# Post-norm attention layer on 8 cores: the rotary rotation as one map on the queries' weights, and the masks multiplied on VectorE

## The edit

A query is rotated by R_q and a key by R_k, and only their product enters the scores. The product of the two rotations is symmetric and has, for each column, one factor for the column itself and one for its neighbour. It is applied to the query weights alone, by four operations of DVE (`turn_wq`) for each pair of heads; the key weights are only split. `fold` and its chunks leave PE, and with them the four half-weight evictions for each pair. The mask multiplications go from POOL to DVE, at the same place in the order. The weights come from the host in the layout that the projections read. The value weights have one buffer in place of two, the order of the weight events is changed, and at the start the first loads go ahead of the constants.

```diff
-        def fold(ev):
...
-            for i in range(4):
-                kc = 4 * h + i
-                ins = e.matmul(po_[:, i * 128:(i + 1) * 128], raw[n % 2][:, kc * 128:(kc + 1) * 128],
-                               rot[c % 2][:, k * 128:(k + 1) * 128], start=True, stop=True)
-            ins.then_inc(s_pj, 1)
+        def turn_wq(ev):
...
+            for i in range(2):
+                e.tensor_tensor(t4[:, :, :, i], r4[:, :, :, 1 - i],
+                                other[:, :, i].unsqueeze(1).broadcast_to([128, 8, 64]),
+                                op=ALU.mult).then_inc(s_turn, 1)
+            e.wait_ge(s_turn, 4 * c + 2)
+            e.tensor_tensor(r3, r3, own, op=ALU.mult).then_inc(s_turn, 1)
+            e.wait_ge(s_turn, 4 * c + 3)
+            e.tensor_tensor(r, r, turn[:], op=ALU.add).then_inc(s_turn, 1)
...
# ScalarE
+                if kind == "wv" and ev[1] >= 1 and ev[2] == 0:
+                    e.wait_ge(s_pj, PJ["V", ev[1] - 1, 19] + 1)
+                if kind == "wq":
+                    e.wait_ge(s_turn, 4 * ev[1] + 4)
+                else:
+                    e.wait_ge(s_raw[n % 2], 16 * (n // 2 + 1))
+                ident_act(hi, src).then_inc(s_whi, 1)
...
# from gpsimd to vector, otherwise unchanged
+            elif kind == "S" and masked(ev[1]):
+                g = ev[1]
...
+                e.wait_ge(s_exp, g + 1)
+                for st in range(2):
...
+                    m = mask[:, m0:m0 + n].unsqueeze(1).broadcast_to([128, 2, n])
+                    ins = e.tensor_tensor(p, p, m, op=ALU.mult)
+                ins.then_inc(s_mask, 1)
...
# order of the side work
-            if c < NC - 2 and i in (1, 3, 6, 8):
-                h = (1, 3, 6, 8).index(i)
-                side.append((("wk", "wq")[h // 2], c + 2, h % 2))
-            if c in (1, 3) and i in (2, 5):
-                side.append(("wv", (c + 3) // 2, i // 5))
+            if c in (2, 4) and i < 2:
+                side.insert(0, ("wv", c // 2 + 1, i))
+            if c < NC - 2 and i in (5, 7):
+                side.append((("wk", "wq")[i // 7], c + 2, 0))
...
# SyncE, start
-        load_rot(0)
         load_raw(0)
-        for dst, src in ((ident, ident_c), (mask, mask_c), (killb, killb_in), (ceps, ceps_c),
-                         (cs, cs_c), (bcol, bqk)):
+        load_x(0)
+        for dst, src in ((cs, cs_c), (bcol, bqk), (ceps, ceps_c)):
```

More of the change, by code:

```diff
@@ L32, in rope_tables @@
     freqs = np.arange(H, dtype=np.float64)[:, None] * inv[None, :]
[L33 to L43, removed]
+    emb = np.concatenate([freqs, freqs], axis=-1).reshape(-1, 2)
+    ca, sa = np.cos(emb[:, 0]), np.sin(emb[:, 0])
+    cb, sb = np.cos(emb[:, 1]), np.sin(emb[:, 1])
+    own = np.stack([ca * ca + sb * sb, sa * sa + cb * cb], axis=1).reshape(-1)
+    other = np.repeat(sb * cb - sa * ca, 2)
+    return np.stack([own, other]) * 0.125
 def step_of(s):
@@ L79, in attention_order @@
 def attention_order():
-    out = [("wk", 0, 0), ("wk", 0, 1)] + [("x", 0, i) for i in range(4)]
+    out = [("wk", 0, 0)] + [("x", 0, i) for i in range(4)]
     wf = 0
@@ L87, in attention_order @@
         if i == 1:
-            out += [("wq", 0, 0), ("wq", 0, 1)]
+            out.append(("wq", 0, 0))
         if i >= 1:
@@ L135 @@
 ORDER = attention_order()
-CHUNKS = ("wk", "wq", "K", "Q", "V", "wt")
+CHUNKS = ("K", "Q", "V", "wt")
 PJ = {ev: n for n, ev in enumerate([e for e in ORDER if e[0] in CHUNKS])}
@@ L140 @@
 NEARLY = len([ev for ev in ORDER[:ORDER.index(("S", 0))] if ev[0] in CHUNKS])
-RAW = [ev for ev in ORDER if ev[0] == "wv" or (ev[0] in ("wk", "wq") and ev[2] == 1)]
+RAW = [ev for ev in ORDER if ev[0] in ("wk", "wq", "wv")]
 MASKS = {}
@@ L156, in build_nc @@
     xq = dram("xq", [NT * T, D])
-    wk, wq, wvt, wot, wf = [dram(n, [D, D]) for n in ("wk", "wq", "wvt", "wot", "wf")]
-    bqk = dram("bqk", [128, 5 * 8])
+    wk, wq, wot, wf = [dram(n, [D, D]) for n in ("wk", "wq", "wot", "wf")]
+    wvt = dram("wvt", [4 * 128, 8 * 256])
+    bqk = dram("bqk", [128, 4 * 8])
     bo, bf = dram("bo", [1, D]), dram("bf", [1, D])
@@ L163, in build_nc @@
     ctx_scr = [dram("ctx_scr_" + s, [128, 8 * NT * T], BF16, "Internal") for s in ("hi", "lo")]
[L165 to L170, removed]
+    rope = rope_tables()
+    rope_c = nc.inline_tensor(np.ascontiguousarray(
+        rope.reshape(2, NC, 128).transpose(1, 0, 2).reshape(1, NC * 256).astype(np.float32)),
+        "rope_c").ap()
+    cs_c = nc.inline_tensor(np.ascontiguousarray(np.concatenate(
+        [r.reshape(NC, 128).T for r in rope], axis=1).astype(np.float32)), "cs_c").ap()
     ident_c = nc.inline_tensor(np.eye(128, dtype=np.float32), "ident_c").ap()
@@ L204, in build_nc @@
     xl = enter(A, "xl", [128, 8 * TOK], BF16)
-    kqw, vw = [None, None], [None, None]
+    kqw = [None, None]
     def weights(i):
@@ L209, in weights @@
                   for n in ("k", "q")]
-        vw[i] = [enter(A, f"wv_{s}{i}", [128, 8 * 256], BF16) for s in ("hi", "lo")]
     weights(0)
+    vw = [enter(A, f"wv_{s}", [128, 8 * 256], BF16) for s in ("hi", "lo")]
+    turn = enter(A, "turn", [128, D])
+    wfst = [[enter(A, f"wfst_{s}{i}", [128, 512], BF16) for s in ("hi", "lo")] for i in range(2)]
     early = []
@@ L218, in build_nc @@
     ph = [enter(A, f"ph{i}", [128, 1024], BF16) for i in range(NPB)]
[L219 to L222, removed]
     pl = [enter(A, f"pl{i}", [128, 1024], BF16) for i in range(NPB)]
@@ L243, in build_nc @@
     cst = [[enter(A, f"cst_{s}{i}", [128, 256], BF16) for s in ("hi", "lo")] for i in range(2)]
-    rot = [enter(A, f"rot{i}", [128, 256]) for i in range(2)]
+    rope_sb = [enter(A, f"rope{i}", [128, 256]) for i in range(2)]
     mask = enter(A, "mask", [128, 256])
     ones = enter(A, "ones", [128, 64], BF16)
[L247 to L250, removed]
+    cs = enter(A, "cs", [128, 16])
+    bcol = enter(A, "bcol", [128, 32])
+    brot = enter(A, "brot", [128, 8])
+    btmp = enter(A, "btmp", [128, 8])
+    warm = enter(A, "warm", [128, 1])
     wfs = [enter(A, f"wfs{i}", [128, 48]) for i in range(2)]
@@ L305, in build_nc @@
     s_raw = [sem(f"raw_in{i}") for i in range(2)]
-    s_rot = [sem(f"rot_in{i}") for i in range(2)]
+    s_rope = [sem(f"rope_in{i}") for i in range(2)]
+    s_small = sem("small_consts_in")
     s_wfr = [sem(f"wfraw_in{i}") for i in range(2)]
@@ L325, in build_nc @@
     s_hi = sem("chunk_hi")
-    s_wvhi = sem("wv_hi_done")
+    s_whi = sem("weights_hi")
     s_phi = sem("probs_hi")
@@ L337, in build_nc @@
     s_lo = sem("chunk_lo")
-    s_wvlo = sem("wv_lo_done")
+    s_wlo = sem("weights_lo")
+    s_turn = sem("wq_turned")
     s_bias = sem("bias_step")
+    s_mask = sem("probs_masked")
     s_p = sem("probs_split")
@@ L386, in bank_free, with weights_ready @@
             return bank_of(n)
-        def fold(ev):
[L389 to L396, removed]
-            for i in range(4):
-                kc = 4 * h + i
-                ins = e.matmul(po_[:, i * 128:(i + 1) * 128], raw[n % 2][:, kc * 128:(kc + 1) * 128],
-                               rot[c % 2][:, k * 128:(k + 1) * 128], start=True, stop=True)
-            ins.then_inc(s_pj, 1)
+        def weights_ready(ev):
+            n = RAW.index(ev) + 1
+            if n > w_seen[0]:
+                e.wait_ge(s_wlo, n)
+                w_seen[0] = n
+        w_seen = [0]
         x_seen = [0]
@@ L428, in project_v @@
             _, cc, j = ev
-            if j == 0:
-                e.wait_ge(s_wvlo, 2 * cc + 2)
-            w_hi, w_lo = vw[cc % 2]
+            weights_ready(("wv", cc, 1))
+            w_hi, w_lo = vw
             bank = bank_free(ev)
@@ L443, in transpose_wf @@
             k = ev[1]
+            if k == 0:
+                e.wait_ge(s_const, 48)
             e.wait_ge(s_wfd, k + 1)
@@ L506, in _ @@
             kind = ev[0]
-            if kind in ("wk", "wq"):
-                fold(ev)
-            elif kind in ("K", "Q"):
+            if kind in ("K", "Q"):
                 project_kq(ev)
@@ L542, in transpose_xd @@
             if t == 0:
+                e.wait_ge(s_init, 3)
                 e.wait_ge(s_cfree, NC * 8)
@@ L596, in chunk_places @@
         t, o = (kslot if kind == "K" else qslot)(ev[1], ev[2])
-        b = ev[1] + (0 if kind == "K" else 8)
-        return t[:, o:o + 512], t[:, o + 512:o + 1024], bank, brot[:, b:b + 1]
+        b = (bcol if kind == "K" else brot)[:, ev[1]:ev[1] + 1]
+        return t[:, o:o + 512], t[:, o + 512:o + 1024], bank, b
     def x_places(i, j):
@@ L604, in x_places, with weight_places @@
         return f, v[0], v[1]
[L606 to L609, removed]
+    def weight_places(ev):
+        kind, c, h = ev
+        r = raw[RAW.index(ev) % 2][:]
+        if kind == "wv":
+            w = slice(h * 1024, (h + 1) * 1024)
+            return r, vw[0][:, w], vw[1][:, w]
+        hi, lo = kqw[c % 2][("wk", "wq").index(kind)]
+        return r, hi[:], lo[:]
     @block.scalar
@@ L614, in ident_act @@
```

(130 more changed lines are left out.)

20 lines of the change are left out of this document (4 added, 16 removed).

## The program it belongs to

```python
q = (x @ Wq.T + bq).reshape(b, s, h, d)          # b 2, s 8192, h 16, d 64
k = (x @ Wk.T + bk).reshape(b, s, h, d)
v = (x @ Wv.T + bv).reshape(b, s, h, d)
# x * cos + x2 * sin; cos and sin depend on the head and the column, not on the token
q = _rope_headaxis(q) / sqrt(d)
k = _rope_headaxis(k)
# windows of 256 queries against 768 keys, valid where |distance| <= 256
probs = softmax(where(valid, q k^T, -inf))
x = layernorm(x + (probs @ v) @ Wo.T + bo)
x = layernorm(x + mx_fp6(x) @ mx_fp6(weight).T + bias)
```

## Baseline

| | |
|---|---|
| time, median of 3 runs | 1450.92 us |
| the profiled execution's own time | 1460.71 us |
| its span on the slowest core | 1459.2 us (all cores 1446.1 to 1459.2) |
| busy: PE, DVE, ACT, POOL | 1336.9, 728.4, 707.8, 234.3 us |
| granted clock of PE, mean of the core | 0.946 |
| chain that ended last, by engine | PE 60%, DVE 15%, ACT 10%, issue 8%, POOL 4% |

### One profiled run, no edit

One profiled execution on the slowest core, in us unless ns is written; L12 is line 12 of the kernel. 1 busy time (PEld: TensorE's weight loads), 2 busy tenths in 40 slices (PEclk: granted clock), 3 DMA queues, 4 the chain that ended last, 5 costly groups with the idle time before them and its releaser, 6 DMA issues.

```text
span 1459.2 us, 30485 instructions; the slowest of 8 cores (1446.1 to 1459.2 us)
## 1 busy us (share of the span) xinstructions
PE 1336.9 (92%) x11904; PEld 843.4 (58%) x11904; DVE 728.4 (50%) x1076; ACT 707.8 (49%) x1046; POOL 234.3 (16%) x228
## 2 busy tenths in 40 slices
PE   4888889999999999999999999996677999999976
PEld 3545557767766766676775776655433444444432
DVE  2566744344433443343343433444546776776772
ACT  2222245455555555565555556667733344344342
POOL 0133321212122112122121122223200000000000
PEclk8877789999999999999999999998888999999988
DMA  9232230000100000110000000004631222121001
GB/s 272 93 115 55 69 84 23 9 30 24 41 30 9 27 27 9 41 32 22 27 9 27 9 9 17 12 13 145 214 98 58 73 73 85 46 73 44 30 15 44
DMA packets 74735, 77.72 MB, mean 53 GB/s; under 512 B 21600, under 2 KB 59744, under 8 KB 74336
## 3 DMA queue, kind: packets, MB, share of 16 engines
q1 hardware_dynamic: 74592, 75.76, 17.2%
HBM read 54.77 MB, written 20.97 MB: 52 GB/s over the span
## 4 chain that ended last, share of the span: by engine, by line
PE 60%; DVE 15%; ACT 10%; issue 8%; POOL 4%; SPq 1%; DMA 1%; DVEq 1%; ACTq 0%; POOLq 0%
PE pv L495 10%; PE pj L422 8%; PE pj L423 8%; PE pj L424 8%; PE sps L468 6%; PE pj L437 3%; PE pj L439 3%; PE pj L438 3%; POOL pf L948 2%; PE pj L399 2%; ACT pf L658 1%; ACT junk L693 1%; ACT junk L696 1%; ACT z L707 1%; DVE tq L879 1%
## 5 line engine op out<-in xcount | busy, mean ns | idle before, releaser
L742 DVE TENSOR_TENSOR pl<-pf,ph 128x1024 bf16<-128x1024 f32 x160 | 199.4, 1263 | 274.0 <-ACT ph L614 272.0
L948 POOL TENSOR_TENSOR pf<-pf,mask 128x256 f32<-128x256 f32 (+1 forms) x192 | 186.0, 990 | 683.5 <-ACT pf L658 683.5
L614 ACT ACTIVATE ph<-pf 128x1024 bf16<-128x1024 f32 x160 | 165.7, 1055 | 83.7 <-POOL pf L948 83.7
L658 ACT ACTIVATE pf<-sps,killb 128x1024 f32<-128x1024 f32 (+2 forms) x232 | 179.6, 846 | 2.3 <-PE sps L468 2.0
L437 PE MATMUL pj<-wv_hi,xh 128*128 128x256 bf16 x528 | 146.6, 278 | 0.0
L439 PE MATMUL pj<-wv_hi,xl 128*128 128x256 bf16 x528 | 146.3, 277 | 0.0
L438 PE MATMUL pj<-wv_lo,xh 128*128 128x256 bf16 x528 | 146.3, 277 | 0.0
L495 PE MATMUL pv<-ph,va 128*64 128x256 bf16 (+1 forms) x1152 | 107.0, 265 | 29.4 <-DVE pl L742 21.2
L566 PE MATMUL pff<-wf_hi,xth 128*128 128x512 bf16 x256 | 99.8, 390 | 20.7 <-DVE xtl L897 16.9
L422 PE MATMUL pj<-xh,wk_hi 128*128 128x512 bf16 x296 | 114.0, 385 | 0.7 <-DVE xl L742 0.7
L423 PE MATMUL pj<-xl,wk_hi 128*128 128x512 bf16 x296 | 113.7, 384 | 0.0
(11 more groups left out here) (153 smaller groups left out, 2397.1 us busy)
## 6 DMA issues: line engine op xcount, KB each, us to landing
xst<-xt SPq DMA_DIRECT2D x20, 512.0 KB, 8.0
xr<-xq SPq DMA_DIRECT2D x16, 512.0 KB, 3.6
out<-ot SPq DMA_DIRECT2D x16, 512.0 KB, 2.7
raw<-wk SPq DMA_DIRECT2D x8, 512.0 KB, 3.6
raw<-wvt SPq DMA_DIRECT2D x8, 512.0 KB, 3.8
wfraw<-wf SPq DMA_DIRECT2D x16, 256.0 KB, 3.5
raw<-wq SPq DMA_DIRECT2D x8, 512.0 KB, 3.4
ctx_scr_hi<-cst_hi SPq DMA_DIRECT2D x64, 64.0 KB, 1.6
```

The lines of the kernel that those rows point to most:

```text
L614: return e.activation(dst, src, AF.Identity, bias=bias, scale=1.0)
L658: ins = e.activation(dst[:, :, p0:p0 + n], src[:, :, p0:p0 + n], AF.Exp, bias=killb[:, key:key + 1], scale=1.0)
L742: sub = lambda o, a, b: e.tensor_tensor(o, a, b, op=ALU.subtract)
L948: ins = e.tensor_tensor(p, p, m, op=ALU.mult)
```

## Forecast, written ahead of the run

The prediction took TensorE to bound the kernel from about 200 to 1000 us. It summed 1451 - 24 (fold) - 4 (start) - 5 (last pair's masks) + 5 (new stalls) = 1423 us, range 1408 to 1438.

## On the chip

Change in run time: -1.6%.

The changed kernel takes 1427.88 us (median of 4 runs, 1427.63 to 1428.20), the kernel before 1451.39 us in the same comparison. The ratio is 0.9837 (95% interval 0.982 to 0.9854): 23.5 us, or 1.6%, faster. The prediction was 1423 us with a range of 1408 to 1438. In some executions the cores of one die take over 1% longer at a lower granted clock; the times and ratios here leave these out.

The account below looks back on a forecast made before the run.

Parts of the forecast that it names:

- the forecast of 28 us: Whole kernel: 1451 - 24 - 4 - 5 + 5 = 1423 us; chance of faster by over 0.2%: 0.91.
- The fold's 24 us on TensorE, "none of it hidden": Between 240 and 1000 us: the fold's float32 matmuls leave TensorE, 24.4 us of its time, shortening the kernel one for one.
- The start, forecast 4 us shorter: First 240 us: little of the fold counts as TensorE partly idles; with first tokens loaded ahead of constants, minus 4 us.
- The masks in the last pair, forecast 5 us: 1000 to 1060 us: exponential, mask and split set the pace; a mask lasting half as long is worth about minus 5.
- The price on VectorE: The 192 masks, at 421 ns for an operation of the same 128x256 shape, add about 81 us to VectorE's 728.
- "Where TensorE bounds, that waiting is worth nothing": Stretch bound by TensorE, about 200 to 1000 us: ScalarE's shorter wait for masks, 71 us before, gains nothing.
- Five us of new stalls through the blocks of turns: Turning query weights takes VectorE 3.8 us per pair in one block, delaying splits behind it: plus 5 us of TensorE stalls.
- The strongest way to end slower: VectorE's masks and turns delay chunk splits; TensorE stalls 0.5 us in 80 rounds, ending at 1458 us; slower: chance 0.06.

## Afterwards

### Why the time fell by 23.5 us, and where the forecast of 28 us was off

The time fell from 1451.4 to 1427.9 us because two things left the path of the attention stage, the fold's float32 matmuls and the waits for GpSimd's masks, and the turn of the query weights on VectorE gives part of it back. Three steps, each a kernel that was run, show the sizes: with the masks alone moved to VectorE the kernel took 1437.8 us, 13.9 us less than before; with the fold gone as well, the loads in their new order and no turn, 1417.8, 20.0 us less; and with the turn, which is the changed kernel, 1427.9, 10.1 us more. The masks count the same from the other side: with them alone put back on GpSimd the changed kernel took 1443.4 us, 15.5 more. The three steps make 24 us against the 23.5 that were timed.

**The fold's 24 us on TensorE, "none of it hidden": the right mechanism, a little too large.** The group's busy time was 24.4 us for 184 matmul records. Two kernels without idle time on TensorE between its first scores and its last key projection, one with the fold and one without, needed 767.1 and 747.3 us there, 19.8 us, and another 1.6 us are a lower granted clock at the entry of the second. That is the 21.4 us by which the fold's 192 records are spaced, 112 ns from start to start. Each is listed with 275 ns, for the next ones already run under its end, and so the group's busy time overstated what its removal gives by some 4 us (25.5 us for 192 records at the same rate). The same number of float32 matmuls put back alone, spaced a little wider, brought the kernel back to 1451.9 us.

**The start, forecast 4 us shorter: wrong, it got 3 to 4 us longer.** The forecast looked at the fold that leaves and the loads that come earlier; without the turn the start is indeed 2.7 us shorter than before (190.5 against 193.2 us). But it charged VectorE's turn only to the middle. At the start TensorE waits for VectorE, and the turn of the first query weights lengthened its wait for them from 8.3 to 13.4 us on one core; the start is 5.6 us longer with it.

**The masks in the last pair, forecast 5 us: right in kind, 7 to 9 us.** With no projections left, the chain of exponential, mask and split sets the pace: in the kernel before, the chain of work that ended last went there from exponentials to GpSimd's masks and back, with 1.42 us for a group's two masks in most steps. The last pair fell from 78.5 to 69.6 us. Moving the masks in this pair alone shortened it to 71.8 us and the whole by 8 us. The price on VectorE was higher than forecast, 98 us for the 192 masks instead of 81, as 64 of them are 128x512 and take up to 694 ns; VectorE had the room.

**"Where TensorE bounds, that waiting is worth nothing": this step failed.** ScalarE waited 71 us for masks, and I held them worthless because TensorE was busy for 199.2 of 200 us. The 0.8 us that were left are the trace of it. In order, behind the mask, ScalarE evicted the value chunks late, and TensorE stood six times 0.8 us for their bank. Moving the masks alone shortened the stretch from the first scores to the last key projection from 773.5 to 767.1 us, all of it at these steps from a value chunk to a query chunk. I put the masks' worth there at nothing, and it is as large as a fourth of the measured gain.

**Five us of new stalls through the blocks of turns: the size is right, the place is not.** The forecast spread them over the pairs. In the pairs there are none: with VectorE busy for 53% there, as forecast, and with the turns in place, TensorE idles for 0.04 of 747.3 us once the handover is mended. The loss, 4.9 us by the median core, is at one place. ScalarE stands before its first exponential for the turn, 5.28 us, and then for value weights, 6.91 us, whose load waits for the buffer in which the turn is made. With that load sent early to another buffer the kernel took 1423.7 us, 4.2 less.

The strongest way to end slower, VectorE's order holding up the splits in each of 80 rounds, did not happen: the same full busy time shows it. The errors of the sum (fold 3 us less, start 7 worse, masks 6 better in the middle and 4 in the last pair) cancel, and that is luck: the forecast of 28 us is close to the 26.7 us of the median core. What is missing to the timed 23.5 is a point that the forecast did not have, the slowest of eight cores. At the handover TensorE's longest wait was 3.1 us on the slowest core, with a granted clock of 0.66 and 0.86 in the 14 us behind it, and 1.2 us on a quick one, at a clock of 1.00; the stretch from the first scores to the last key projection took 754.5 and 750.7 us on them, where all eight cores had taken 773.5 or 773.6.

### What to carry to other kernels

The last half per cent of idle time on a saturated engine is to be asked for its releaser before a wait on another engine is called free: here six waits of 0.8 us led from the bank to the eviction to the mask. Price what leaves a pipelined engine by the spacing of its instructions and not by the busy time of their group. When a step moves from the saturated engine to one with room, look for the stages where the saturated engine is idle, since there the receiver's time and its buffers come onto the path; here the turn cost 10.1 of 33.6 us there. And where waits differ from core to core, the slowest core pays more than the median.

### What the runs showed of the hardware

- A two-input float32 multiplication of 128x512 elements that reads and writes every second element (the turn) took 684 ns on VectorE (681 to 694), and a mask of the same number, in runs of 256 elements, 694 ns at most: the stride cost nothing.
- A float32 product of 128x128x128 stands in the profile as two matmul records of 275 ns. They start 112 ns apart, where a bf16 matmul of 128x512 starts 216 ns after the one before.
- VectorE's splits of 128x1024 lasted up to 1450 ns while GpSimd was multiplying masks and at most 1226 ns without it, median 1225 and 1224; the mean fell from 1262 to 1222 ns. On core 1 before the change, 47 of 160 splits overlapped a mask in time, and the 32 that lasted over 1235 ns are all among them; with the masks put back on GpSimd the longest was 1449 ns again. The Trainium skill, page "GPSIMD Engine Reference", section "1. Specifications", states that the two engines share their SBUF interfaces, with contention for VectorE instructions that have two SBUF inputs. The trace agrees in that the long splits vanish with GpSimd's work; 40 ns on each split is small beside the masks themselves.
- The stretch from the first scores to the last key projection had the same length on all eight cores within 0.1 us before the change (773.5 to 773.6) and with the masks moved alone (767.0 to 767.1), and spreads over 4 us (750.5 to 754.5) with the late value weights. The longer wait was followed by the lower granted clock: 3.1 us and then 0.66 on core 1, 1.2 us and then 1.00 on core 5.
